# Moving the third keys product and the last mean product by one unit each, with their weight halves

### Which function is being tuned?

```
xn = (x - mean(x)) / sqrt(var(x) + eps)
q  = xn @ Wq          # per head, 512 -> 16 x 32
k  = ctx @ Wk
v  = ctx @ Wv
p  = softmax(where(mask == 0, -inf, q @ k.T / sqrt(32)))
x  = x + (p @ v) @ Wo.T
x  = x + ffn(layernorm(x))
```

### Which lines change?

The third keys product goes from behind the first unit's scores (unit 0) to behind the second's (unit 1). The third mean product goes from unit 1 to unit 2, behind the second q product. The high half of the third keys' weights is made after the first unit's exponentials and no longer before them, and its low half after the first power of unit 0; the high half of wk 3 and wq 2 and wv 2 go a unit later, and the centring of wq 2, with its low half, goes from unit 1 to unit 2. No product is added or dropped.

```diff
 PLAN = {
-    0: [("M", 1), ("K", 1), ("K", 2)],
-    1: [("M", 2)],
-    2: [("Q", 0, 1, WHOLE)],
+    0: [("M", 1), ("K", 1)],
+    1: [("K", 2)],
+    2: [("Q", 0, 1, WHOLE), ("M", 2)],
     3: [("K", 3)],
...
 PREPARE_HI = {
-    0: [("wq", 1), ("wk", 3)],
-    1: [("wq", 2), ("wv", 0), ("wv", 1), ("wv", 2)],
+    0: [("wk", 2), ("wq", 1)],
+    1: [("wk", 3), ("wv", 0), ("wv", 1)],
+    2: [("wv", 2), ("wq", 2)],
     3: [("wv", 3), ("wq", 3), ("lora", 0)],
...
 PREPARE_LO = {
     0: [("centre", 1), ("stats", 0, 1), ("wq", 1), ("stats", 0, 2)],
-    1: [("centre", 2), ("stats", 0, 3), ("wq", 2)],
-    2: [("centre", 3)],
+    1: [("stats", 0, 3)],
+    2: [("centre", 2), ("wq", 2), ("centre", 3)],
...
 POWERS = {
-    0: [("stats", 0, 1), ("stats", 0, 2)],
+    0: [("stats", 0, 1), ("wk", 2), ("stats", 0, 2)],
     1: [("stats", 0, 3), ("wk", 3)],
...
@@ scalar
                 prepare(("wk", 1))
-                prepare(("wk", 2))
                 for u in range(ALL_UNITS):
...
```

### What does the profiler show before the change?

One profiled execution on the slowest core, in us unless ns is written; L12 is line 12 of the kernel. 1 busy time (PEld: TensorE's weight loads), 2 busy tenths in 40 slices (PEclk: granted clock), 3 DMA queues, 4 the chain that ended last, 5 costly groups with the idle time before them and its releaser, 6 DMA issues.

```text
span 355.5 us, 5982 instructions; the slowest of 8 cores (352.4 to 355.5 us)
## 1 busy us (share of the span) xinstructions
PE 338.2 (95%) x1931; PEld 292.8 (82%) x1931; DVE 266.2 (75%) x713; ACT 183.2 (52%) x509; POOL 128.4 (36%) x160
## 2 busy tenths in 40 slices
PE   5869999999999999999999999999999999999996
PEld 5758887778888777878668999899898998999874
DVE  3978789998979995468878669396585775856746
ACT  2847999999987898256734032222331333221120
POOL 9147977777764666046500400300302003000000
PEclk9889999999999999999999999999999999999999
DMA  6992707300003012106001000304004021020006
GB/s 147 256 281 68 167 14 242 114 2 0 3 1 123 1 42 78 59 1 185 2 0 29 32 2 4 119 0 124 0 2 121 2 78 44 2 64 2 0 2 236
DMA packets 14703, 23.56 MB, mean 66 GB/s; under 512 B 3568, under 2 KB 5872, under 8 KB 14192
## 3 DMA queue, kind: packets, MB, share of 16 engines
q1 hardware_dynamic: 14672, 23.17, 21.9%
HBM read 20.28 MB, written 2.10 MB: 63 GB/s over the span
## 4 chain that ended last, share of the span: by engine, by line
PE 74%; DVE 11%; DMA 4%; ACT 4%; POOL 3%; issue 2%; SPq 2%; DVEq 0%; POOLq 0%; ACTq 0%
PE banks L897 23%; PE banks L735 22%; PE banks L664 15%; DVE probs L1508 4%; DMA wk_raw<-Wk 4%; PE banks L892 3%; PE banks L577 2%; PE banks L757 2%; PE banks L587 2%; DVE pT L1338 2%; ACT probs L1127 1%; PE banks L707 1%; SPq L494 1%; DVE xrow L1686 1%; POOL wk L1845 1%
## 5 line engine op out<-in xcount | busy, mean ns | idle before, releaser
L897 PEld LDWEIGHTS banks<-w2s,hid 128*128 128x128 f32 x576 | 76.4, 189 | 2.6
L897 PE MATMUL banks<-w2s,hid 128*128 128x270 f32 x576 | 77.7, 289 | 0.0
L1228 ACT ACTIVATE hid<-hid_raw 128x512 fp32r<-128x512 f32 x32 | 20.2, 633 | 93.9 <-DVE hid_raw L1568 93.9
L1952 POOL TENSOR_TENSOR w_raw<-w_raw 128x256 f32<-128x256 f32 x28 | 24.2, 865 | 116.0 <-DMA w_raw<-Wf 114.3
L1686 DVE TENSOR_TENSOR xrow<-banks,xrow 128x540 f32<-128x540 f32 (+1 forms) x64 | 45.0, 709 | 19.1 <-PE banks L897 18.4
L1127 ACT ACTIVATE probs<-probs,neg_top 128x154 f32<-128x154 f32 x128 | 52.5, 418 | 3.1 <-DVE neg_top L1508 3.0
L735 PE MATMUL banks<-xops,w1s 128*128 128x512 f32 x210 | 53.0, 393 | 0.0
L735 PEld LDWEIGHTS banks<-xops,w1s 128*128 128x128 f32 x210 | 38.3, 188 | 7.7 <-DVE hid_raw L1568 0.5
L1508 DVE CUSTOM_DVE_ANT_0 probs<-banks,bias,rstd 128x154 f32<-128x154 f32 x128 | 40.6, 373 | 4.4 <-PE banks L577 2.9
L1906 POOL TENSOR_TENSOR normed<-probs,inv_total 128x512 f32<-128x512 f32 x32 | 33.4, 1043 | 21.9 <-DVE inv_total L1517 21.7
L577 PE MATMUL banks<-keys,qT 128*128 128x308 f32 x128 | 27.6, 326 | 4.5 <-DVE qT L1338 2.7
(11 more groups left out here) (155 smaller groups left out, 603.7 us busy)
## 6 DMA issues: line engine op xcount, KB each, us to landing
w_raw<-Wf SPq DMA_DIRECT2D x16, 512.0 KB, 4.1
out<-xrow SPq DMA_DIRECT2D x8, 256.0 KB, 2.2
wq_raw<-Wq SPq DMA_DIRECT2D x4, 256.0 KB, 12.2
wk_raw<-Wk SPq DMA_DIRECT2D x4, 256.0 KB, 11.5
xT_raw<-xT SPq DMA_DIRECT2D x4, 256.0 KB, 8.1
xrow<-x SPq DMA_DIRECT2D x4, 256.0 KB, 12.3
wv_raw<-Wv SPq DMA_DIRECT2D x1, 1024.0 KB, 15.6
xT_raw<-xT SPq DMA_DIRECT2D x1, 1024.0 KB, 5.9
```

The source lines that it names most:

```text
L897: done = pe.matmul(y_place(p, t, s)[:, half, 0:DZ // 2], rows, w2(p, i, b)[:, cols], start=(i == 0 and m == 0), stop=(i == 1 and m == 2))
L1952: nc.gpsimd.tensor_tensor(own[:, to, :], own[:, one, :], own[:, two_, :], op).then_inc(w1_sums, 1)
```

### How long did it take before?

| | |
|---|---|
| time, median of 3 runs | 356.86 us (356.1 to 357.0) |
| profiled execution, span of the slowest core (core 5) | 355.5 us |
| spans of the 8 cores | 352.4 to 355.5 us |
| PE busy | 338.2 us (95%) |
| DVE busy | 266.2 us (75%) |
| ACT busy | 183.2 us (52%) |
| POOL busy | 128.4 us (36%) |
| mean granted TensorE clock of core 5 | 0.990 |

### Did it help?

Change in run time: +1.5%.

The kernel after takes 362.26 us (median of 4 runs, 362.05 to 362.54) against 356.82 us before (median of 4, 356.1 to 357.0); the ratio is 1.0151 with a 95% interval of 1.0137 to 1.0166, about 5.4 us.

What follows compares the result with a forecast made beforehand. TensorE (95% busy) was taken to bound the kernel, through the third q product's start; a shift of minus 0.1 to plus 1.0 us and a possible clock fall gave 356.86 + 0.8 = 357.7 us, range 355.9 to 359.4.

Steps and rivals of the forecast that it cites:

- the second unit's scores go into a gap of 2.40 us: Ahead of the third keys product, TensorE's wait for wk 2's low half takes in the second unit's scores, 0.9 to 1.2 us.
- minus 0.1 to plus 1.0: Net shift in us of q and the third q product, after what was saved ahead is given back.
- from q to the third q product: The fifth unit's scores and the third q product were to follow 0.9 us behind the ready q.
- The low half gets no earlier: Low half of wk 2: keys product at 24.9 us instead of 24.58, behind about 1.8 us of idle time.
- The mean product at 1.1 us: On TensorE behind the second q product: 1.1 us, ending at about 31.3 us at full clock, 32.4 with the clock low.
- The terms from the keys product to the mean product: On TensorE at full clock: keys product 1.7, scores 0.9, q product 2.96, mean product 1.1, ending at about 31.3 us.
- The chain of 5.5 us behind the mean product: VectorE's centring and low half with ScalarE's wait (about 2.75), fourth scores 1.2, q's halves 0.2 + 1.41; q at 36.9 to 38.0 us.
- The clock may fall again and cost another microsecond or so: Ahead of the fifth scores TensorE idles some 2 us more; a clock fall there may cost about a microsecond.
- the likeliest case: Whole kernel: 0.8 us longer, 356.86 + 0.8 = 357.7 us.
- The other side: Shorter gap keeps the clock up, VectorE a microsecond sooner, third q product 1.2 us earlier: 355.6 us; chance of faster 0.12.

### Why was the prediction wrong?

The prediction forecast 0.8 us more, 357.7 us, with a range of 355.9 to 359.4; the kernel took 5.4 us more, 362.26 us. It had the right mechanism in view, a round through VectorE that ends in a later q, but it held this round against the wrong state of before and made some of its terms too small. The main cause of the outcome: the last mean product, done behind the second q product, and the weights made from it a unit later, finish too late. VectorE works in program order and stands before them, so q comes late, TensorE idles 2.45 to 3.22 us before the fifth unit's scores, and on six of eight cores its clock is halved for a part of the work behind that. With this half of the change alone the kernel took 360.43 us, with the other half alone (the third keys product and its weight halves moved) 358.36 us, against 356.92 us before.

- **That the second unit's scores go into a gap of 2.40 us and something is saved ahead: wrong for seven of eight cores.** That wait for the low half of wk 2, the weights of the third keys product, and the half clock behind it were read on core 5, the slowest of the profiled execution. There the rows of wk 2 had landed late: ScalarE waited 4.44 us for them. On no other core did TensorE wait there: on core 2 the second and third keys products ran as one row of 24 matmuls. So on seven cores nothing could be saved, and core 5's span (355.5 us) was only 0.4 us above the next one's (355.1). The third q product started 16.6 to 17.4 us behind the first scores on those cores, and 19.3 on core 5. After, it started at 20.6 us on cores without a low clock ahead of it: 3.8 us later on core 2 (16.84 to 20.63), where the prediction had minus 0.1 to plus 1.0.
- **On core 5 itself it started 3.5 us later (19.28 to 22.82)**, so the reading of one core is not all of it. Most of the rest is in the terms below: the mean product took 0.8 us longer than put down, VectorE's round 0.7 us longer, and from q to the third q product it was 1.65 us where the prediction had 0.9, as the fifth scores and the transposes ran at half clock.
- **"The low half gets no earlier": right, and it is a loss by itself.** On seven cores the low half had been ready before it was wanted; its new place behind the first exponentials and a power made a gap of 0.65 to 1.9 us there, and 2.5 on core 5, where the prediction had about 1.8. The change gave all cores the lateness that the transfer had given core 5. The keys product and its halves moved alone cost 1.4 us.
- **The mean product at 1.1 us: wrong, it takes 1.89 us at full clock.** The prediction gave no row for 1.1; it is the rate of the keys product, whose 12 matmuls of 256 columns take 1.67 us, for eight of them. The row of before on core 5 showed 1.99 us, partly at the low clock; on core 2 before it took 1.89 us too, for what the kernel writes as four matmuls and the row counts as eight. (The terms from the keys product to the mean product add up to 31.56 us and not to 31.3; the rows overlap by some 0.15 us each, so little hangs on that.)
- **The chain of 5.5 us behind the mean product: right on five cores.** It took 5.4 to 5.5 us there (on core 2 from 32.05 to 37.56 us) and 6.0 to 6.2 us on cores 0, 5 and 6, as the low half of wq 2 took 1.31 to 1.48 us instead of 0.71 to 0.80, having begun while GpSimd was at the low half of a wv. Those are the three cores with a wait for q above 3 us.
- **"The clock may fall again and cost another microsecond or so": right in kind, and left out of the likeliest case.** On six of the eight cores the third q product took 3.4 to 4.9 us instead of 3.04. Filling the wait with matmuls that nobody reads took about 2 us off (362.26 to 360.12 us). That the slowest of eight cores sets the time, so that a fall on some of them counts nearly in full, would explain why it is so much; no run tests that.
- **The other side, by which VectorE gets through its list a microsecond sooner: no run showed that.** (Its 355.6 us also lies below the range that was stated.) With VectorE's work on the weights moved behind q, the fifth scores came 2.2 to 2.8 us sooner on most cores, but the third q product then waited for the weights: 362.78 us.

What stays open: how the 3.8 us of the mean product's half divide between its place on TensorE and that of the halves on ScalarE. With the mean product put ahead of the q product and the halves left a unit late, the time was 360.62 us, between the 362.26 us of the kernel after and the 358.36 us with product and halves both put back.

### What carries over to other kernels?

A wait on the slowest core of one profile is not yet the kernel's: look at the same place on the other cores, counted from a common event, before a gap is offered as room. For a product whose result other engines turn into weights, count the whole round (product, VectorE, ScalarE, VectorE) back from its use, and see what else stands behind it in the in-order list. A wait on another engine can hide a late transfer one step further back: follow it to its first cause. Idle time on TensorE in one piece can be dearer than the same time in crumbs: behind single waits of 1.7 to 3.2 us the next products ran at half clock on some cores, and behind waits of under 1 us for q they did on none. A filler can show what share of a loss that is.

### What did the runs show of the hardware?

- Behind like waits the granted clock fell on some cores and not on others. In the kernel after, cores 2 and 4 kept 1.00 behind waits of 2.5 us, while core 0 stood at 0.51 to 0.52 from 38 to 45 us behind 3.1 us. With the mean product moved alone, all eight cores waited 2.43 to 2.46 us; the clock fell on four and stayed at 1.00 on four. With VectorE's work on the weights moved behind q, core 1 fell behind a wait of 1.73 us, and four cores with 1.71 to 1.72 us kept 1.00. Matmuls of 2.17 us on a constant tile, put into the wait of the kernel after, kept the clock at 1.00 there in all cores. The Trainium skill (TensorE: Matmul & The Clock Gate, "What's actually happening") says that the low clock is the default and that activity releases it. The filled run fits that in so far as the clock stayed up with TensorE at work in the wait; what decides between like waits is not shown here.
- A subtraction on VectorE with both operands in on-chip memory (SBUF) took 1.48 us instead of 0.69 where a GpSimd subtraction had begun before it. On core 5 of the kernel after:

```profile
34.19 2.97 POOL L1897 TENSOR_TENSOR wv<-wv_raw,wv 128x512 fp32r<-128x512 f32 x2
...
34.56 1.48 DVE L1338 TENSOR_TENSOR wq<-wq_raw,wq 128x512 fp32r<-128x512 f32 x1 [0.70 <-ACT wq L1024]
```

  The Trainium skill (SBUF — State Buffer, "Who interferes with whom") says that such an operation shares a port pair with GpSimd's reads and that the one that starts first holds it for its whole instruction. The rows fit: the row above holds two GpSimd subtractions, one alone takes 1.28 us (39.31 us, same core), so by this estimate the first ended at 35.47 us and VectorE's at 36.04, 0.57 us behind it; worked out in the same way, the distance is 0.56 us on core 0 and 0.55 us on core 2, though VectorE's subtraction took 1.34 us on the one and 0.79 us on the other.
